# Expert tiles added into the output by an accumulating scatter, and their rows turned by VectorE

**Profile.** How to read it: one execution, slowest core, us unless ns; L and a number is a source line. 1 busy time by engine, 2 the same in 40 slices (tenths; PEclk the granted TensorE clock), 3 DMA queues, 4 the chain that set the end, 5 groups by cost and what they waited for, 6 DMA issues and landing times.

```text
span 1728.5 us, 35466 instructions
## 1 busy us (share of the span) xinstructions
PE 1438.4 (83%) x11154; PEld 1194.4 (69%) x11155; DVE 808.4 (47%) x2455; ACT 510.4 (30%) x1440; POOL 454.7 (26%) x535
## 2 busy tenths in 40 slices
PE   0699999999999999999999997799999888993000
PEld 0679889888988988988888895566666666662000
DVE  8545465456456455546544635222222222223675
ACT  0134224314313413422431440233333333331000
POOL 4231342343244134134224102000000000003775
PEclk9989999999999999999999998899999999997555
DMA  9300010010011011001001104355556565555886
GB/s 377 130 2 20 26 44 36 8 44 36 8 44 42 8 38 44 34 10 44 36 8 42 42 1 177 103 188 174 186 164 205 176 217 197 174 167 170 249 252 178
DMA packets 68732, 177.23 MB, mean 103 GB/s; under 512 B 10720, under 2 KB 12896, under 8 KB 63840
## 3 DMA queue, kind: packets, MB, share of 16 engines
q1 hardware_dynamic: 49312, 97.17, 16.3%
q0 software_dynamic: 19392, 79.71, 13.9%
HBM read 106.58 MB, written 70.25 MB: 102 GB/s over the span
## 4 chain that ended last, share of the span: by engine, by line
PE 59%; DVE 13%; DMA 8%; issue 8%; SPq 7%; POOL 5%; ACT 0%; DVEq 0%; POOLq 0%; ACTq 0%
PE bank L1066 28%; PE bank L1217 7%; PE bank L1300 4%; PE bank L1293 4%; DMA expert_results<-w_bx 4%; PE bank L1159 4%; DMA w_bx<-expert_rows 4%; PE bank L1121 3%; DVE gt L823 3%; POOL w_bx L473 3%; PE bank L1149 2%; PE bank L1052 2%; PE bank L1046 2%; SPq L324 2%; POOL w_r L473 1%
## 5 line engine op out<-in xcount | busy, mean ns | idle before, releaser
L985 DVE COPY w_bx<-bank 128x512 f32 x108 | 74.7, 692 | 339.1 <-PE bank L1300 310.5
L1066 PE MATMUL bank<-xT,w_bx 128*128 128x128 f32 x2048 | 232.1, 276 | 0.0
L1066 PEld LDWEIGHTS bank<-xT,w_bx 128*128 128x128 f32 x2048 | 230.8, 193 | 0.0
L429 POOL TENSOR_SCALAR_AFFINE_SELECT rd<-rd 128x512 f32<-128x512 f32 x64 | 40.6, 634 | 475.4 <-ACT rd L539 475.4
L1293 PEld LDWEIGHTS bank<-xT,w_bx 128*128 128x128 f32 x928 | 114.9, 197 | 48.7 <-issue 47.5
L617 ACT ACTIVATE us<-bank 128x128 f32<-128x128 f32 x216 | 59.9, 277 | 278.8 <-PE bank L1293 278.8
L435 POOL DMA_INDIRECT expert_rows<-xn,slot_now x96 | 94.7, 986 | 177.9 <-DVE macc L898 153.6
L503 ACT ACTIVATE bx<-bank 128x512 f32<-128x512 f32 x64 | 38.2, 597 | 327.9 <-PE bank L1066 327.9
L1217 PE MATMUL bank<-w_o,gt 128*128 128x512 f32 x256 | 117.5, 612 | 15.8 <-DVE gt L823 15.8
L1293 PE MATMUL bank<-xT,w_bx 128*128 128x128 f32 x928 | 117.8, 282 | 14.7 <-issue 14.0
L1066 PEld LDWEIGHTS bank<-xT,w_c 128*128 128x128 f32 x1024 | 116.8, 192 | 12.1 <-issue 12.1
(11 more groups left out here) (260 smaller groups left out, 2299.8 us busy)
## 6 DMA issues: line engine op xcount, KB each, us to landing
w_bx<-expert_rows SPq DMA_DIRECT2D x112, 256.0 KB, 2.7
expert_results<-w_bx SPq DMA_DIRECT2D x108, 256.0 KB, 2.0
w_bx<-in_experts POOLq DMA_DIRECT2D x14, 1024.0 KB, 6.0
w_o<-in_experts POOLq DMA_DIRECT2D x14, 1024.0 KB, 6.0
expert_rows<-x2T SPq DMA_DIRECT2D x32, 256.0 KB, 3.0
w_bx<-in_w_bx SPq DMA_DIRECT2D x1, 4096.0 KB, 14.7
h_and_shared<-h SPq DMA_DIRECT2D x16, 256.0 KB, 2.0
w_c<-in_w_c SPq DMA_DIRECT2D x1, 2048.0 KB, 19.0
```

Of the source, the lines that this page charges most:

```text
L985: dve.tensor_copy(y_ring[:, slot_of(tile)], bank[3][:, :]).then_inc(y_ready, 1)
L1066: mm = pe.matmul(dst[:, P * m:P * m + P], w[:, k, cols + P * m:cols + P * m + P], xT[:, k, :], start=(k == 0), stop=(k == KT - 1))
```

**Starting point.**

| what | value |
| --- | --- |
| median of 3 runs (lowest to highest) | 1736.01 us (1728.48 to 1738.42) |
| the profiled execution, its time and span | 1730.09 us, 1728.5 us |
| PE, share of the span | 1438.4 us, 83% |
| DVE | 808.4 us, 47% |
| ACT | 510.4 us, 30% |
| POOL | 454.7 us, 26% |
| mean granted TensorE clock | 0.941 |

**Reference program.**

```python
def _route(xf, Wr, br):
    s = sigmoid(xf @ Wr.T + br)                    # 2048 x 32
    sg = s.reshape(T, 8, 4)
    top_g = top_k(top_k(sg, 2)[0].sum(-1), 4)[1]   # four of eight groups
    ...
    idx = top_k(masked, 6)[1]                      # six experts of each token
    w = take_along_axis(s, idx, axis=1)
    w = w / (w.sum(-1, keepdims=True) + 1e-20)
    return idx, w * 2.5

gate = zeros((T, 32)).at[arange(T)[:, None], idx].add(w)
def step(acc, ew):
    w1, w2, g = ew                                 # 256 x 512, 512 x 256
    h = square(relu(xf @ w1.T)) @ w2.T
    return acc + g[:, None] * h, None
moe_out = scan(step, zeros_like(xf), (W1, W2, gate.T))
shared = square(relu(x @ Ws1.T)) @ Ws2.T
h = h + shared + moe_out
```

**Patch.** Each row in an expert's list now carries the token's 32 gates and its number behind the 512 values. The rows of a tile come in as four loads that put 32 x 128 pieces side by side, so that one transpose of VectorE in 32 x 32 blocks gives the turned tile; the first weights of the experts are laid out in the matching order. VectorE scales the result by the row's own gate at the eviction, and an indirect DMA of GpSimd's queue adds the tile to the output, where the token tiles with the shared expert's part have been stored. Adds wait for those of earlier experts. The combine stage, the copies of ScalarE, and the stores of results are gone. Rings have two slots, and SyncE's queue loads the weights.

```diff
-            def load_x(tile):
-                row = list_row(sp, tile)
+            def load_x(tile):
+                row_of = list_row(sp, tile)
                 wait_alone(sp, xs_ready, tile + 1, waited_sp)
-                wait_alone(sp, x_in, 16 * (tile + 1), waited_sp)
-                sp.dma_start(x_ring[:, slot_of(tile)], lists[bass.ds(row, P), :]).then_inc(x_in, 16)
+                wait_alone(sp, x_in, 64 * (tile + 1), waited_sp)
+                tile_rows = lists[bass.ds(row_of, P), :]
+                for b in range(4):
+                    sp.dma_start(x_ring[:, bass.ds((tile % RING) * D + P * b, P)],
+                                 tile_rows[32 * b:32 * b + 32, 0:D].rearrange("r (a x) -> a r x", a=4)).then_inc(x_in, 16)
+                wait_alone(sp, meta_ready, tile + 1, waited_sp)
+                wait_alone(sp, m_in, 16 * (tile + 1), waited_sp)
+                sp.dma_start(m_ring[:, slot_of(tile, ROW - D)], tile_rows[:, D:ROW]).then_inc(m_in, 16)
+
+            def load_expert(four, par, more):
+                base, n = expert_of(sp, WB * four + par)
+                with sp.Fori(0, n) as i:
+                    load_x(base + i + RING)
+                if more:
+                    wait_alone(sp, y2_done, base + n, waited_sp)
+                    sp.dma_start(w_exp[par], t["experts"][bass.ds(WB * four + par + WB, 1)].rearrange("o p n -> (o p) n")
+                                 ).then_inc(w_in[par], 16)
...
+            def add_rows(par):
+                pool.indirect_dma_start(out=sums_dram, out_offset=bass.IndirectOffsetOnAxis(ap=add_to[par][:, 0:1], axis=0),
+                                        in_=y_pair[par], in_offset=None, compute_op=ALU.add).then_inc(added[par], 16)
...
+            with pool.Fori(1, all_pairs(pool)) as pr:
+                for par in range(2):
+                    earlier = [added_before(pool, 2 * pr + par, i) for i in range(2)]
+                    wait_alone(pool, y_ready, 2 * pr + par + 2, waited_pool)
+                    for i in range(2):
+                        wait_alone(pool, added[i], earlier[i], waited_pool)
+                    add_rows(par)
...
+            def turn_x(tile, par):
+                dve.wait_ge(x_in, 64 * (tile + 2))
+                dve.wait_ge(h_done, 2 * tile)
+                dve.transpose(xsT[:, :, :].rearrange("p k (b r) -> p b k r", b=4),
+                              x_ring[:, D * par:D * par + D].rearrange("p (b k x) -> p b k x", b=4, k=KT)).then_inc(xs_ready, 1)
+                of_x(tile, par)
...
+            def two_tiles(pr, first=False):
+                for par in range(2):
+                    tile = 2 * pr + par
+                    turn_x(tile + 1, 1 - par)
+                    if not first:
+                        dve.wait_ge(added[par], 16 * pr)
+                    dve.wait_ge(y2_done, tile + 1)
+                    tt(add_to[par][:, 0:1], own_row[:, par:par + 1], spare[:, 0:1], ALU.add)
+                    ts_(y_pair[par], bank[3][:, :], own_gate[:, par:par + 1], None, ALU.mult).then_inc(y_ready, 1)
...
-                    turn_x(tile + 1)
                     pe.wait_ge(y_ready, tile + 1)
```

More of the change, by code:

```diff
@@ L37 @@
 CAP = NT * P + P
+ROW = D + EXP + 16
+IDCOL = D + EXP
 def out_half(c, hh):
@@ L153, in build @@
         posf = sb("posf", [P, 8])
-        table = sb("table", [1, 2, P + EXP], I32)
+        table = sb("table", [1, 3, P + EXP], I32)
         experts = sb("experts", [1, 2, EXP], I32)
-        first_rows = sb("first_rows", [P, 2])
+        pairs = sb("pairs", [1, 2], I32)
+        of_tile = sb("of_tile", [P, 8])
+        half_base = sb("half_base", [P, 4], I32)
         number = sb("number", [P, 1])
-        behind = sb("behind", [P, EXP])
-        pick = sb("pick", [P, 4, TOPK], U32)
-        gnow = sb("gnow", [P, 4, TOPK])
+        spare = sb("spare", [P, 1])
+        token = sb("token", [P, 1])
+        expert_at = sb("expert_at", [P, P + 2])
+        valid_at = sb("valid_at", [P, P + 2])
+        own_gate = sb("own_gate", [P, 2])
+        own_row = sb("own_row", [P, 2])
+        only = sb("only", [P, EXP])
+        add_to = [sb(f"add_to{i}", [P, 1], U32) for i in range(2)]
         slot_now = sb("slot_now", [P, TOPK], U32)
-        chosen = sb("chosen", [P, NT, 8])
-        place_in = sb("place_in", [P, NT, 8])
-        gate = sb("gate", [P, NT, 8])
         bank = [ctx.enter_context(nc.psum_tensor(f"bank{i}", [P, 512], F32)) for i in range(8)]
-        lists = nc.dram_tensor("expert_rows", [EXP * CAP, D], F32, kind="Internal").ap()
-        results = nc.dram_tensor("expert_results", [NT * P * TOPK + P, D], F32, kind="Internal").ap()
-        h3_dram = nc.dram_tensor("h_and_shared", [NT, P, D], F32, kind="Internal").ap()
+        lists = nc.dram_tensor("expert_rows", [EXP * CAP, ROW], F32, kind="Internal").ap()
+        sums_dram = t["out"]
+        out_tiles = sums_dram.rearrange("(g p) d -> g p d", p=P)
         s_pre = sem("s4d_inputs_loaded")
@@ L205, in build @@
         mask_ready, rank_done, slot_ready = (sem(n) for n in ("mask_ready", "rank_done", "slot_ready"))
-        out_tiles = [t["out"][c] for c in range(NB)]
         block = ctx.enter_context(nc.Block())
@@ L226, in build @@
         w2 = [w_exp[par][:, KT * MH:].rearrange("p (k d) -> p k d", k=MH // P) for par in range(WB)]
[L227 to L231, removed]
+        x_ring, m_ring = w_bx[:, 2, 0:2 * D], w_bx[:, 3, 0:2 * (ROW - D)]
+        y_pair = [w_c[:, i, 0:D] for i in range(2)]
+        xsT, hu = xT, us[:, 0:2, :]
         zeros_ready, zeros_in = sem("zeros_ready"), sem("zeros_stored")
@@ L234, in build @@
             "counts_done", "tiles_ready", "sums_done", "first_rows_ready", "rows_turned", "table_ready"))
-        tb_step, rings_done = sem("table_step"), sem("rings_done")
+        tb_step = sem("table_step")
         w_first, w_in = sem("first_experts_loaded"), [sem(f"expert_weights_loaded{i}") for i in range(4)]
-        x_in, xs_ready, trx_done, xsT_ready = (sem(n) for n in ("x_tile_loaded", "xs_ready", "xs_transposed", "xsT_ready"))
+        x_in, m_in, xs_ready, meta_ready = (sem(n) for n in ("x_tile_loaded", "gates_loaded", "xs_ready", "gates_read"))
         h_done, relu_step, hu_ready = (sem(n) for n in ("h_done", "relu_step", "hu_ready"))
[L239 to L245, removed]
+        y2_done, y_ready, meta_step = (sem(n) for n in ("expert_y_done", "expert_y_ready", "meta_step"))
+        added = [sem(f"expert_y_added{i}") for i in range(2)]
+        RING = 2
         def expert_of(engine, e):
@@ L255, in all_tiles, with all_pairs, added_before, slot_of @@
             return engine.snap(before + own)
+        def all_pairs(engine):
+            return engine.value_load(pairs[0:1, 0:1], min_val=EXP // 2, max_val=P // 2)
         def list_row(engine, tile):
             return engine.value_load(table[0:1, 0, bass.ds(tile, 1)], min_val=0, max_val=EXP * CAP - P)
[L261 to L266, removed]
+        def added_before(engine, tile, par):
+            return engine.value_load(table[0:1, 1 + par, bass.ds(tile, 1)], min_val=16, max_val=16 * (P // 2 + 1))
+        def slot_of(tile, n):
+            return bass.ds((tile % RING) * n, n)
         @block.sync
@@ L328, in _ @@
             with sp.Fori(0, RING) as tile:
                 load_x(tile)
[L330 to L358, removed]
+            with sp.Fori(0, EXP // WB - 1) as four:
+                for par in range(WB):
+                    load_expert(four, par, True)
+            for par in range(WB):
+                load_expert(EXP // WB - 1, par, False)
+            wait_alone(sp, x_in, 64 * (all_tiles(sp) + RING + 1), waited_sp)
+            wait_alone(sp, m_in, 16 * (all_tiles(sp) + RING + 1), waited_sp)
@@ L368, in _ @@
             pool.memset(dtx[:, :, :], 0.0)
-            pool.iota(number[:, :], pattern=[[1, 1]], base=0, channel_multiplier=1,
-                      allow_small_or_imprecise_dtypes=True)
+            for column, base in ((number, 0), (spare, NT * P), (token, -P)):
+                pool.iota(column[:, :], pattern=[[1, 1]], base=base, channel_multiplier=1,
+                          allow_small_or_imprecise_dtypes=True)
             pool.memset(macc[:, :], 0.0)
@@ L459, in _ @@
             pool.wait_ge(table_ready, 1)
[L460 to L478, removed]
+            pool.wait_ge(s_h3, 16 * (NT + 1))
+            def add_rows(par):
+                pool.indirect_dma_start(out=sums_dram, out_offset=bass.IndirectOffsetOnAxis(ap=add_to[par][:, 0:1], axis=0),
+                                        in_=y_pair[par], in_offset=None, compute_op=ALU.add).then_inc(added[par], 16)
+            pool.wait_ge(y_ready, 2)
+            add_rows(0)
+            pool.wait_ge(y_ready, 3)
+            pool.wait_ge(added[0], 16)
+            add_rows(1)
+            with pool.Fori(1, all_pairs(pool)) as pr:
[6 more added lines that the diff above has]
+            for par in range(2):
+                wait_alone(pool, added[par], 16 * all_pairs(pool), waited_pool)
```

(143 more changed lines are left out.)

50 lines of the change are left out of this document (19 added, 31 removed).

**Outcome.** New time over old: 1.096, so slower.

The kernel after takes 1899.12 us (median of 4 runs, 1895.13 to 1909.04) against 1734.78 us for the kernel before, measured beside it: a ratio of 1.096, 95% interval 1.0905 to 1.1015. It is slower by 9.6%, where 1672 us had been forecast.

The account below looks back on a forecast made before the run. TensorE was taken to bound the expert stage at 3.94 us a tile unstalled, with row supply just above that pace. The sum was 1736 - 147 + 83 = 1672 us, range 1595 to 1765.

Parts of the forecast that it names:

- The combine stage goes: After the last expert tile's eviction, 153.6 us of gathering, combining and storing gives way to one add: about 147 us off.
- The supply of rows: SyncE's loads per expert tile: 4 x 0.35 + 2.7 is 4.1 us, about 4.5 with waits, just above TensorE's pace.
- Weights ahead of the rows in the same queue: At expert changes, weights needing 6.0 us to land precede the next rows: about 3 us stall for each of 28, 84 us.
- The transposes leave TensorE: In the expert stage, four transposes leave TensorE, taking perhaps 0.3 us off each tile.
- The way to a slower kernel: Expert stage: ordered adds taking 10 us to land, two output tiles buffered; 208 us, about 1797 us in all; slower 0.24.
- Routing and tables change by a few us: Routing and the tables were claimed to change by only a few us.

Follow-up runs that it names:

- the scatter alone: Kernel after, but rows by one load into four slots, VectorE copying, TensorE turning, ScalarE copying out as before: 1657.9 us, ratio 0.9603 to the kernel before.

**Why the prediction was wrong.**

**The main cause.** The change loads the rows of each tile by four loads whose outer dimension is only 4, one tile at a time, and that chain (3.18 us of issuing, 2.9 us of landing, 0.26 us to the next issue) sets a pace of 6.33 us a tile where TensorE had needed 3.94 us. With the four loads replaced by one of whole rows, which leaves out the arranging of the pieces and keeps all adds, the kernel took 1643.99 us instead of 1899.12 us. With the same pieces brought to the same places by four loads whose outer dimension is 32, it took 1720.3 us: 179 us of the loss hang on the way the four loads are cut. (Each load of the other cut also writes 32 partitions and not 128; no run separates that from the dimension.) The packets show what the cut does: 4 small ones close each load of the change, 16 each load of the other cut; at most 8 pieces of rows moved at once in the change, up to 22 in the other cut; and the 512 pieces of a tile took 4.1 us against 2.0 us. I read this as loads that are spread over 4 of the 16 DMA engines, the same few for each of the four; the trace does not say which engine had a packet. The Trainium skill, "DMA: Bandwidth & Descriptors", section "Why a DMA increments its semaphore by 16 and not by 1", states that the number of engines is the largest, up to 16, that divides the slowest dimension on both sides, and that for a load issued as these are, from SyncE, only the engines used post their closing write. By that rule it is 4 engines for the change and 16 for the other cut; the trace agrees, with 440 x 12 = 5,280 more small packets in the other cut.

**Step by step.**

- *The combine stage goes, about 147 us less.* Right: the time behind the last eviction fell from 153.6 us to 13.7 us, 140 us less. An add landed 5.0 us after its issue, where 6 us had been assumed.
- *The supply of rows is at 4 x 0.35 + 2.7 = 4.1 us a tile, 4.5 us with waits, just above TensorE's pace.* This is the step that failed, and it failed in the price of an issue; the sum of the forecast gave the supply next to nothing. 0.35 us was carried over from a load of 128 whole rows. One issue of the change took 589 ns, and 0.86 us from one start to the next, so four took 3.18 us instead of 1.4 us, and the last load landed 2.9 us later. The mechanism was right (a serial chain of issues and one landing), and its size was off by 1.8 us a tile, 6.33 us against 4.5 us, which is some 195 us over 107 tiles. The price had been carried over from a load of another shape, and the shape made the difference.
- *Weights ahead of the rows in the same queue, 3 us at each of 28 changes of expert, 84 us.* The size was about right: the 107 tiles took 753 us, 28 of them took over 8 us, as many as there are changes of expert; at 6.25 us, the mean of the other 79, all would take 669 us, which leaves 84 us. The reason was not. With the weights moved to ScalarE's queue the kernel took 1897.91 us, and the tiles at a change of expert stayed long. The traffic of 1 MB beside the rows remains as a cause; it was not varied by itself. The cut of the rows has a part in it: with the outer dimension of 32 and the weights as in the change, no tile took over 7.9 us.
- *The transposes leave TensorE.* True, and worth nothing here, since TensorE waited 245.1 us for VectorE's transpose, which waited 504.4 us for rows. With one load of whole rows, VectorE's transpose kept (1643.99 us, one run), and with TensorE's transposes and four slots (1657.9 us) the times are within 14 us of each other, which is about what runs of one kernel differ by.
- *The way to a slower kernel was to be an add that lands 10 us after the eviction.* It did not happen: at the last tile the add was issued 1.74 us after the eviction had begun, an add landed 5.0 us after its issue (at most 9.3 us), and VectorE never waited for one in the kernel after. That the kernel got slower, for which the forecast had given a chance of 0.24, came by another way. Only once the rows come fast do the adds show: with the scatter alone VectorE waited 175.7 us for them, and that kernel is still 4% faster than the one before, a ratio of 0.9603.
- *Routing and tables change by a few us.* Missed: the first expert tile is evicted 27.6 us later. The last token tile's scatter begins 21.2 us later (1072.90 to 1094.13 us); a token tile takes 62.06 us before and up to 64.7 us after. The later start is there with every form of the load tried (first eviction at 1119.1 to 1128.9 us). Why the token tiles slowed was not tried, and stays open.

**Where the 255 us of the quartered load lie.** One load of whole rows: 1643.99 us. The same in 512-byte pieces: 1657.74 us, 14 us more, not clear of noise with one run each. Four loads of those pieces with an outer dimension of 32: 1720.3 us, 63 us more, for three more issues in a chain that hides behind TensorE only while it is shorter than a tile. The outer dimension of 4: 1899.12 us, 179 us more. Letting two tiles be in flight, with the weights on ScalarE's queue, took back 150 us even with that dimension (1748.39 us); a landing read there took 4.4 us instead of 2.9 us.

**What to carry to other kernels.**

Price a load by its shape: look at the outermost dimension on both sides, and when a rearranging load can be cut in several ways, take one in which it is not small on either side (32 took 1720.3 us where 4 took 1899.12 us, with the same pieces in the same places). When one tile's loads wait for the landing of the tile before, add issues, landing and restart, and compare the sum with the time of a tile on the engine that is to be fed; below it the chain hides, above it every tile pays (here 3.01 us hid behind TensorE, 4.86 us and 6.33 us did not). When a change has two halves, run each alone: here one was a gain of 4% and hid under the loss of the other.

**What the runs showed of the hardware.**

The issue of a load from SyncE took 325 to 345 ns with 32 or 128 whole rows, 401 ns with 512 pieces in one load, 326 ns with 128 pieces under an outer dimension of 32, and 589 ns with 128 pieces under one of 4: the number of pieces mattered less than the shape. An accumulating scatter of 128 rows held GpSimd for 1557 ns, where the scatter of rows into the lists took 1000 ns (L426 of the same page), and landed in 4.5 to 9.3 us.

The starved TensorE also lost clock. Between 1500 and 1600 us its granted clock was 0.84 of full speed, where it was 0.98 in the kernel before between 1500 and 1580 us. Sixteen matmuls that began at 1518.44 us, after 5.72 us of waiting, took 3.78 us at a granted clock of 0.50 (1.2 GHz), where the sixteen of the next tile took 1.95 us at 1.00 (2.4 GHz). That didn't set the pace, since rows came later still.

```profile
1518.44 3.78 PE L1271 MATMUL bank<-xT,w_o 128*128 128x128 f32 x16 [5.72 <-DVE xT L985]
...
1524.87 1.95 PE L1271 MATMUL bank<-xT,w_o 128*128 128x128 f32 x16
```
